# An attention stage of a fused transformer kernel: where the weight products, their loads, one transposition and the stacking transfers stand

## The chip, the cores and the metric

One Trainium2 chip, eight NeuronCores. Each core runs the same program on its own data: the four sequences of 512 tokens each go to two cores, which split only the last attention between them. The engines of a core are TensorE (PE), VectorE (DVE), ScalarE (ACT), GpSimd (POOL) and SyncE (SP); each runs its own list of instructions in order and waits on semaphores. The time is that of the slowest core, in microseconds (us) of device time, from a launch to its end.

## The reference

Eight residual blocks on a state of 512 tokens by 128 channels for each sequence:

```python
x = x + attn_a0(layernorm(x))     # 16 heads of 8 channels, q and k normalised per head
x = x + local(layernorm(x))       # six layers: windowed attention (16 heads of 64) and a gated MLP
x = x + attn_b0(layernorm(x))     # 16 causal heads of 8, through a latent of 32
x = x + local(layernorm(x))       # the same six layers, same weights
x = x + linear_attn(layernorm(x)) # feature map, no softmax
x = x + swiglu(layernorm(x))
x = x + attn_b1(layernorm(x))     # 16 causal heads of 8
x = x + swiglu(layernorm(x))
```

What matters here is the first line and one property of the second. In a local layer the attention's output is `softmax(...) @ (z @ Wv) @ Wo`; the kernel multiplies `Wv` and `Wo` of each head into one matrix beforehand. These are the products of this text: six layers, 16 heads each, computed once, during the first attention, and kept in a DRAM buffer (`wvo_scratch`) from which both local blocks load them.

## The kernel before

Every part of the model is a stage: five generators, one for each engine, that yield after each step `k`. A weaver runs the steps in an order written out by hand, with guests joined into hosts at given steps (`INTO_NORM` and the like). Within an engine the order of the code is the order of execution; there is no scheduler.

**The three softmax attentions.** `small_attention(core, "norm")` is the first, `small_attention(core, "latent")` the third block, `split_attention` the seventh. Queries and keys of 8 channels are cut into three bfloat16 pieces (`cut_pieces`, L1475 and L1480), and the nine products of pieces are computed as one matmul of 72 rows, "stacked" operands `qs` and `ks`. The first four heads (`BUILT`) are stacked by matmuls with picking matrices (`build`, L1299) and copied out by ACT (queries, `keep_built`, L1497) and DVE (keys, L1594). The other twelve heads are stacked by DMA in three groups of four (`STACK_HEADS`): the pieces are stored to DRAM (`store_cut`, L1136) and read back with repetition (`stack_keys`, L1149, `stack_queries`, L1142). Rows that nothing stacks must hold ones or zeros, so POOL clears `ks` (`set_ones`, L1205) and `qs` (L1218) at the stage's first step.

Step `k` (0 to 15) then computes the scores of head `k` in four pieces (L1340, three PSUM banks in turn) and DVE reduces each to row maxima (L1653). Nine steps later (`LAG`) the head's scores are computed again, turned and with the maxima subtracted (L1363), and ACT takes the exponential into a ring of eight slots of `pt` (L1554).

**The products.** The first six slots of that ring hold, before heads need them, each layer's `Wv` and `Wo` (`load_weights`, L1158 and L1159) and then its products. One layer has three parts: TURN (PE transposes `Wv` in eight pieces, L1424, ACT copies them out, L1467), LOWER and UPPER (16 matmuls each, L1439; ACT copies them to the slot, L1572 and L1575). A TURN waits for the UPPER copy of the layer before it, as both use PSUM banks 3 and 4; the first turned scores wait for the last UPPER copy (`made_act`). The list that places the 18 parts in steps is

```python
PRODUCT_STEPS = [1, 2, 2, 3, 3, 4, 4, 5, 5, 6, 6, 6, 7, 7, 7, 8, 8, 8]
```

in the order TURN, LOWER, UPPER of layer 0, then of layer 1, and so on. Within a step PE does its scores first, then its turned scores, then preparation, building and products.

**Two more pieces that move.** At step 3 PE transposes nine small columns of per-layer constants out of `layer_rows` (L1293) into a PSUM bank and DVE copies them to `core.ffc` (L1716 to L1719). `layer_rows` is loaded by SP at the end of its step -15 (L1196, L1197), behind all the stacking. In that same step ACT waits until all cut pieces are stored; only the latent attention has stacking to issue there.

## Time and profile before

| | us |
|---|---|
| three runs | 1180.85, 1182.62 (median), 1184.41 |
| profiled execution, its own time | 1186.52 |
| its span on core 0, the slowest core | 1184.7 |
| spans of the eight cores | 1173.5 to 1184.7 |
| first attention, up to its last residual addition | 0 to 133.8 |
| first local block | 133.8 to 566 |
| latent attention | 566 to 638 |
| second local block | 638 to 1075 |
| linear attention, MLP, last attention, MLP (joined) | 1075 to 1184.7 |

The span runs from the first to the last instruction of the core; the profiled execution's own time holds 1.8 us around it. The granted clock is the share of TensorE's full 2.4 GHz that was let through in a stretch: 1.00 is 2.4 GHz, 0.50 is 1.2 GHz.

### The profile page before, as it was taken

The numbers are of one execution on the slowest core, as the hardware profiler recorded it, in microseconds if no ns is written. First come the engines' busy times: TensorE is split into PE (matmuls) and PEld (weight loads), VectorE is DVE, ScalarE is ACT, GpSimd is POOL, SyncE is SP. The second block draws the span as 40 slices with busy tenths as digits, with TensorE's granted clock in tenths as the row PEclk, the third lists the DMA queues.
The fourth block names the chain that finished last, engine by engine and source line by source line (L and its number), as shares of the span: only waits on it lengthen the run. The fifth ranks groups of instructions, "written<-read, shape, count | busy, mean of one in ns | idle before, by whom it ended". The sixth has DMA issues, their size and how long they took to land.

```text
span 1184.7 us, 35247 instructions; the slowest of 8 cores (1173.5 to 1184.7 us)
## 1 busy us (share of the span) xinstructions
PE 1059.4 (89%) x14448; PEld 620.3 (52%) x14466; DVE 859.5 (73%) x1486; ACT 874.1 (74%) x2234; POOL 607.5 (51%) x504
## 2 busy tenths in 40 slices
PE   5579689999999899996787899999999999967797
PEld 2342235666656556665442356666566665644354
DVE  6354368888898799883583788888988889834362
ACT  4268368999989889996354689999999998954344
POOL 3002067767776876671130777677767676620020
PEclk9799899999999999997698999999999999978787
DMA  8272202011020200000115020111102000000020
GB/s 248 75 257 90 89 2 73 2 56 38 20 74 27 74 2 20 3 2 1 59 30 178 1 74 2 56 38 27 67 20 74 10 25 2 2 25 15 1 59 5
DMA packets 28480, 56.97 MB, mean 48 GB/s; under 512 B 4140, under 2 KB 20506, under 8 KB 24480
## 3 DMA queue, kind: packets, MB, share of 16 engines
q1 hardware_dynamic: 27264, 47.83, 12.8%
q10 hardware_dynamic: 1056, 6.88, 1.5%
q8 instruction: 115, 1.88, 0.7%
q14 instruction: 45, 0.37, 0.1%
HBM read 46.00 MB, written 8.59 MB: 46 GB/s over the span
## 4 chain that ended last, share of the span: by engine, by line
PE 51%; DVE 8%; ACT 4%; issue 2%; ACTq 0%; DVEq 0%; POOL 0%
PE ps L482 9%; PE ps L527 8%; PE ps L516 5%; PE ps L543 5%; PE ps L488 2%; PE ps L583 2%; PE ps L577 2%; PE ps L570 2%; PE ps L497 2%; PE ps L561 1%; PE ps L557 1%; DVE ssq L823 1%; DVE rb L817 1%; DVE nm L1653 1%; PE ps L2051 1%
## 5 line engine op out<-in xcount | busy, mean ns | idle before, releaser
L413 POOL TENSOR_TENSOR ra<-ra,rb 128x1024 f32<-128x1024 f32 x96 | 226.7, 2361 | 105.5 <-DVE rb L817 105.5
L527 PE MATMUL ps<-wvo,z 128*32 128x512 f32 x1536 | 213.1, 604 | 2.9 <-ACT vs L659 2.9
L482 PE MATMUL ps<-wq,z 128*128 128x512 f32 x384 | 185.4, 606 | 11.4 <-DVE rb L817 6.9
L424 POOL TENSOR_TENSOR qkr<-ra,inv 128x1024 f32<-128x1024 f32 x96 | 182.9, 1905 | 12.8
L680 ACT ACTIVATE pr<-ps,neg 128x64 f32<-128x64 f32 x768 | 167.8, 345 | 4.0 <-DVE neg L792 4.0
L809 DVE TENSOR_TENSOR ra<-ps,rope 128x1024 f32<-128x1024 f32 x96 | 116.9, 1218 | 71.8 <-ACT sq L651 71.8
L659 ACT ACTIVATE vs<-ps 128x512 f32<-128x512 f32 x192 | 112.8, 588 | 55.7 <-PE ps L527 55.2
L817 DVE TENSOR_TENSOR rb<-ps,rope 128x1024 f32<-128x1024 f32 x96 | 116.3, 1212 | 0.0
L823 DVE TENSOR_REDUCE ssq<-sq 128x16 f32<-128x1024 f32 x96 | 116.0, 1208 | 0.0
L516 PEld LDWEIGHTS ps<-kt,qt 64*32 64x32 f32 x6144 | 89.9, 107 | 46.9 <-ACT ps L687 31.3
L651 ACT ACTIVATE sq<-ps 128x1024 f32<-128x1024 f32 x96 | 97.9, 1020 | 21.5 <-PE ps L482 21.3
L432 POOL TENSOR_TENSOR pn<-pr,rden 128x512 f32<-128x512 f32 x96 | 100.2, 1044 | 17.8 <-DVE rden L798 17.5
L516 PE MATMUL ps<-kt,qt 64*32 64x64 f32 x6144 | 105.4, 218 | 2.2 <-DVE kt L828 2.2
L543 PE MATMUL ps<-vs,pt 128*32 128x128 f32 x2976 | 105.4, 279 | 0.0
L482 PEld LDWEIGHTS ps<-wq,z 128*128 128x128 f32 x384 | 66.8, 194 | 66.0 <-issue 52.0
L543 PEld LDWEIGHTS ps<-vs,pt 128*32 128x32 f32 x2976 | 79.4, 111 | 11.7 <-issue 1.9
L792 DVE TENSOR_REDUCE neg<-ps 128x8 f32<-128x512 f32 x96 | 65.7, 684 | 26.9 <-PE ps L516 26.8
L417 POOL TENSOR_SCALAR ssq<-ssq 128x16 f32<-128x16 f32 x96 | 23.4, 244 | 119.8 <-DVE ssq L823 119.5
L1653 DVE TENSOR_REDUCE nm<-ps 128x1 f32<-128x512 f32 (+3 forms) x128 | 65.5, 580 | 24.2 <-PE ps L1340 13.4
L832 DVE TENSOR_REDUCE den<-pr 128x8 f32<-128x512 f32 x96 | 65.3, 680 | 5.0 <-ACT pr L680 3.6
L838 DVE STREAM_TRANSPOSE pt<-pn 128x512 f32<-128x512 f32 x96 | 67.7, 706 | 1.4
L1231 POOL CAST mcut<-mf 16x128 bf16<-16x128 f32 x8 | 2.3, 282 | 126.4 <-ACT mf L1491 126.4
(318 smaller groups left out, 2023.4 us busy)
## 6 DMA issues: line engine op xcount, KB each, us to landing
wvo<-wvo_scratch SPq DMA_DIRECT2D x12, 1024.0 KB, 5.8
wq<-in_L_ffn_Wqkv SPq DMA_DIRECT2D x12, 1024.0 KB, 6.2
wvo_scratch<-pt ACTq DMA_DIRECT2D x6, 1024.0 KB, 5.6
w<-in_L_ffn_W SPq DMA_DIRECT2D x12, 341.0 KB
pt<-in_L_ffn_Wqkv SPq DMA_DIRECT2D x6, 512.0 KB, 8.3
pt<-in_L_ffn_Wo SPq DMA_DIRECT2D x6, 512.0 KB, 8.9
w<-in_L_ffn_W SPq DMA_DIRECT2D x12, 128.0 KB
ks<-norm_pieces SPq DMA_DIRECT2D x9, 96.0 KB
```

Source lines behind the costliest of these rows:

```text
L413: pool.tensor_tensor(ra[:, m % 2, :, :], ra[:, m % 2, :, :], rb[:, :, :], ALU.add).then_inc(sum_done.sem, 1)
L424: pool.tensor_tensor(qkr[:, m % 2, :, :].rearrange("p s (h c) -> p (s h) c", c=HD), ra[:, m % 2, :, :].rearrange("p s (h c) -> p (s h) c", ...
L432: pool.tensor_tensor(pn[:, m % 2, :, :], pr[:, m % 2, :, :], rden[:, m % 2, :, None].to_broadcast([P, 8, KEYS]), ALU.mult).then_inc(pn_don ...
L482: pe.matmul(PJ[:, qk, :], z[:, tile_cols(n)], wq[l % 2][:, at:at + 512], start=True, stop=True).then_inc(pj_ready.sem, 1)
L516: last = pe.matmul(SB[32 * j:32 * j + 32, at:at + KEYS], qt[rows, m % 2, (2 * i + p) * TB + w, :], kt[rows, 4 * up + 2 * i + p, t * P + w ...
L527: last = pe.matmul(VP[32 * j:32 * j + 32, :], z[:, w * WIN:w * WIN + WIN], wvo[l % 2][:, j, :], start=True, stop=True)
L543: last = pe.matmul(PO[32 * w:32 * w + 32, t * P:t * P + P], pt[:, m % 2, i * TB + w, half, :], vs[:, v, 2 * up + i, :], start=up == 0 and ...
L659: act.activation(vs[:, w, :, :].rearrange("p u c -> p (u c)"), VP, ACT.Copy).then_inc(v_kept.sem, 1)
L680: last = act.activation(pr[:, m % 2, i, :], SB[:, i * KEYS:i * KEYS + KEYS], ACT.Exp, bias=neg[:, m % 2, i:i + 1])
L809: dve.tensor_tensor(ra[:, m % 2, :, :].rearrange("p s (h c) -> p s h c", c=HD), both, table, ALU.mult)
L817: dve.tensor_tensor(rb[:, :, :].rearrange("p s (h e c) -> p s h e c", h=8, e=2), swapped, table, ALU.mult).then_inc(rope_done.sem, 1)
L823: dve.tensor_reduce(ssq[:, m % 2, :], sq[:, :, :].rearrange("p s (h c) -> p (s h) c", c=HD), AX.X, ALU.add).then_inc(ss_done.sem, 1)
```

## The change

- In all three attentions PE builds head 0 from all its pieces and only then head 1; before, the two heads alternated within each piece.
- In the norm and latent attentions queries and keys are stored in two buffers in the layout in which they are read back (the last attention did so already): two stores a piece in place of one, one transfer for the queries of a group in place of three, three for the keys as before.
- In the norm attention POOL begins its clearings only after DVE has made the picking matrices.
- The weights of layers 3 to 5 are loaded after the first, second and third group of stacks, not at the start.
- The 18 product parts take other steps: TURN of a layer goes into the step of the products before it.
- The constants are transposed at step 10, not 3.

```diff
+FFC_STEP = 10
-PRODUCT_STEPS = [1, 2, 2, 3, 3, 4, 4, 5, 5, 6, 6, 6, 7, 7, 7, 8, 8, 8]
+PRODUCT_STEPS = [1, 2, 2, 2, 3, 3, 4, 5, 5, 5, 6, 6, 6, 7, 7, 7, 8, 8]
...
-    loads = 2 * PARTS
+    loads = 1 + PARTS
-    pieces = nc.dram_tensor(f"{kind}_pieces", (2, PARTS, P, SEQ), BF16, kind="Internal").ap()
+    query_pieces = nc.dram_tensor(f"{kind}_query_pieces", (PARTS, SD, SH, SEQ), BF16, kind="Internal").ap()
+    key_pieces = nc.dram_tensor(f"{kind}_key_pieces", (SD, PARTS, SH, SEQ), BF16, kind="Internal").ap()
...
-        return 2 * s + h + 1 if h < 2 else 2 * h + s + 1
+        return 2 * h + s + 1
...
-            sp.dma_start(pieces[:, p].rearrange("s r t -> r s t"), cut[:, p, :, :]).then_inc(cut_stored.sem, 16)
+            sp.dma_start(query_pieces[p].rearrange("c h t -> (c h) t"), cut[:, p, 0, :]).then_inc(cut_stored.sem, 16)
+            sp.dma_start(key_pieces[:, p, :, :], cut[:, p, 1, :]).then_inc(cut_stored.sem, 16)
...
+            queries = query_pieces[:, :, STACK_HEADS[i], :].rearrange("p c h t -> (p c) (h t)")
+            sp.dma_start(qs[0][0:STACK, STACK_HEADS[i], :].rearrange("r h t -> r (h t)"), queries[:, None, :].to_broadcast([SLOT, PARTS, queries.shape[1]])).then_inc(ld_stack[i].sem, 16)
...
+            keys = key_pieces[:, :, STACK_HEADS[i], :].rearrange("c e h t -> (c e) (h t)")
             for p in range(PARTS):
...
+                sp.dma_start(ks[0][SLOT * p:SLOT * p + SLOT, STACK_HEADS[i], :].rearrange("r h t -> r (h t)"), keys).then_inc(ld_stack[i].sem, 16)
...
-                for l in range(DEPTH):
+                for l in range(DEPTH - len(STACK_HEADS)):
                     load_weights(l)
...
                 for i in range(len(STACK_HEADS)):
                     stack_keys(i)
                     if i < SP_QUERIES:
                         stack_queries(i)
+                    if kind == "norm":
+                        load_weights(DEPTH - len(STACK_HEADS) + i)
...
+                if kind == "norm":
+                    pool.wait_ge(picks_made.sem, PICKS)
                 set_ones(0)
...
-                if k == 3:
+                if k == FFC_STEP:
+                    pe.wait_ge(max_kept.sem, max_kept.at(FFC_STEP // 4))
                     pe.wait_ge(ld_small.sem, ld_small.at(16 * 4))
...
-                        for h in built_at(k):
-                            build(h, p, s)
+                        build(0, p, s)
+                for s in range(2):
+                    for p in range(PARTS):
+                        build(1, p, s)
...
-                    if kind == "norm" and g == 0:
+                    if kind == "norm" and g == FFC_STEP // 4:
                         pe.wait_ge(ffc_kept.sem, ffc_kept.at(1))
...
-            if kind == "norm" and k == 3:
+            if kind == "norm" and k == FFC_STEP:
                 dve.wait_ge(prep_pe.sem, prep_pe.at(2))
```

ACT's `stack_queries` of the latent attention changes as SP's does, the building order and `built_count` of `split_attention` as shown, and the counts of the semaphores follow. `into_small` is written anew; the steps at which guests join come out the same.

## Rows read from the trace of the kernel before

**Rows 1.** Cores view: span and mean granted clock of the slowest core.
```profile
core 0: 1184.7 us, clock 0.942
```

**Rows 2.** Windows: length, busy us (instructions) of PE, PEld, DVE, ACT, POOL, clock, DMA.
```profile
39.20:48.40 9.20, 0.05 (x1) 0.06 (x1) 1.32 (x3) 0.00 (x0) 0.00 (x0) 0.63 0.38 119
48.40:60.10 11.70, 9.41 (x55) 6.50 (x55) 2.98 (x8) 3.40 (x5) 1.67 (x5) 0.56 0.00 0
...
71.50:77.10 5.60, 4.49 (x48) 3.20 (x48) 2.47 (x5) 3.15 (x5) 0.09 (x1) 1.00 0.84 272
```

**Rows 3.** Timeline, first 21 us: start, duration, instruction, idle time before it.
```profile
3.11 3.51 POOL L1205 MEMSET ks<- 128x4096 f32 x1
...
4.29 0.30 SPq L1166 DMA_DIRECT2D gb_rows<-in_L_attn_a_k_beta  x1
...
4.83 1.93 DVE L1608 CAST ident<-ident 128x128 bf16<-128x128 f32 x1
...
6.68 3.61 POOL L1218 MEMSET qs<- 64x4096 f32 x1
6.69 4.25 DVE L1612 TENSOR_SCALAR xn<-xt,moments,rstd 128x128 f32<-128x128 f32 x4
...
10.86 0.40 DVE L1617 TENSOR_REDUCE pt<-raw 128x32 f32<-128x256 f32 x1
...
12.37 0.29 DVE L1685 COPY pick_keys<-ident 128x144 bf16<-128x144 bf16 x1
...
19.99 0.55 DVE L1697 TENSOR_SCALAR xf<-x,gb 128x512 f32<-128x512 f32 x1
```

**Rows 4.** Timeline, 21 to 34 us: the stores, the building and the first product part.
```profile
21.05 0.48 SPq L1159 DMA_DIRECT2D pt<-in_L_ffn_Wo  x1
...
25.02 0.62 PE L1299 MATMUL ps<-cut,pick_keys 128*72 128x512 bf16 x2
...
26.71 2.48 DVE L1653 TENSOR_REDUCE nm<-ps 128x1 f32<-128x512 f32 x4
...
31.40 0.81 PE L1299 MATMUL ps<-cut,pick_keys 128*72 128x512 bf16 x3
...
32.54 1.07 ACT L1497 ACTIVATE qs<-ps 72x512 bf16<-72x512 f32 x2 [6.12 <-DMA norm_pieces<-cut]
...
33.23 1.07 PE L1424 MATMUL ps<-ident,pt 128*128 128x128 f32 x8 [1.02 <-issue]
```

**Rows 5.** Timeline, 35 to 83 us: product parts, and the first turned scores.
```profile
35.62 2.06 PE L1439 MATMUL ps<-pt,out 64*128 64x128 f32 x32
...
37.80 1.03 ACT L1575 ACTIVATE pt<-ps 128x1024 f32<-128x1024 f32 x1
...
71.47 1.04 PE L1424 MATMUL ps<-ident,pt 128*128 128x128 f32 x8
...
77.07 1.04 PE L1424 MATMUL ps<-ident,pt 128*128 128x128 f32 x8
...
82.58 0.38 PE L1363 MATMUL ps<-qs,ks 128*128 128x512 bf16 x1 [1.30 <-ACT pt L1575]
```

**Rows 6.** Timeline, 48 to 50 us: the transposed constants and DVE's first copy.
```profile
48.35 1.19 PE L1293 MATMUL ps<-ident,layer_rows 6*128 6x6 f32 x9 [9.17 <-DMA layer_rows<-in_L_ffn_b]
...
49.58 0.19 DVE L1716 COPY ffc<-ps 128x30 f32<-128x30 f32 x1 [9.06 <-PE ps L1293]
```

**Rows 7.** DMA issues: queue, number, size of each, median us to landing.
```profile
pt<-in_L_ffn_Wqkv SPq DMA_DIRECT2D x6, 512.0 KB, 8.3
...
xt<-in_L_attn_a_x SPq DMA_DIRECT2D x1, 256.0 KB, 2.8
```

**Rows 8.** Timeline of DVE in the latent attention and in the last one.
```profile
584.08 1.28 DVE L1594 CAST ks<-ps 72x512 bf16<-72x512 f32 x2 [3.84 <-PE ps L1299]
...
590.26 3.27 DVE L1653 TENSOR_REDUCE nm<-ps 128x1 f32<-128x512 f32 x8 [0.20 <-PE ps L1340]
...
1127.89 1.28 DVE L2156 CAST ks<-ps 72x512 bf16<-72x512 f32 x2 [1.21 <-PE ps L1944]
```

More of the change, by code:

```diff
@@ L1135, in store_cut, with stack_keys @@
             sp.wait_ge(piece_cut.sem, piece_cut.at(2 * p + 2))
[L1136 removed]
+            sp.dma_start(query_pieces[p].rearrange("c h t -> (c h) t"), cut[:, p, 0, :]).then_inc(cut_stored.sem, 16)
+            sp.dma_start(key_pieces[:, p, :, :], cut[:, p, 1, :]).then_inc(cut_stored.sem, 16)
         def stack_queries(i):
[L1139 to L1140 removed]
+            queries = query_pieces[:, :, STACK_HEADS[i], :].rearrange("p c h t -> (p c) (h t)")
+            sp.dma_start(qs[0][0:STACK, STACK_HEADS[i], :].rearrange("r h t -> r (h t)"), queries[:, None, :].to_broadcast([SLOT, PARTS, queries.shape[1]])).then_inc(ld_stack[i].sem, 16)
+        def stack_keys(i):
+            keys = key_pieces[:, :, STACK_HEADS[i], :].rearrange("c e h t -> (c e) (h t)")
             for p in range(PARTS):
[L1142 to L1149 removed]
+                sp.dma_start(ks[0][SLOT * p:SLOT * p + SLOT, STACK_HEADS[i], :].rearrange("r h t -> r (h t)"), keys).then_inc(ld_stack[i].sem, 16)
         def maxima(g):
@@ L1458, in stack_queries @@
         def stack_queries(i):
-            heads = STACK_HEADS[i]
-            queries = pieces[0].rearrange("e (c h) t -> c e h t", h=SH)[:, :, heads, :].rearrange("c e h t -> c e (h t)")
-            for p in range(PARTS):
-                act.dma_start(qs[0][SLOT * p:SLOT * p + SLOT, heads, :],
-                              queries[:, p, None, :].to_broadcast([SD, PARTS, queries.shape[2]])).then_inc(ld_stack[i].sem, 16)
+            queries = query_pieces[:, :, STACK_HEADS[i], :].rearrange("p c h t -> (p c) (h t)")
+            act.dma_start(qs[0][0:STACK, STACK_HEADS[i], :].rearrange("r h t -> r (h t)"), queries[:, None, :].to_broadcast([SLOT, PARTS, queries.shape[1]])).then_inc(ld_stack[i].sem, 16)
         def keep_turned(l):
@@ L1760, in small_attention @@
         e.leave(16 * loads)
-    cut_stored.leave(16 * PARTS * BATCH)
+    cut_stored.leave(16 * 2 * PARTS * BATCH)
     for e in ld_m:
@@ L1877, in built_count @@
     def built_count(h, s):
-        return 2 * s + h + 1 if h < 2 else 2 * h + s + 1
+        return 2 * h + s + 1
     def sync(sp):
@@ L1956, in build_heads @@
                             pe.wait_ge(rest_left.sem, rest_left.at(s + 1))
-                        for h in built_at(k):
-                            build(h, p, s)
+                        build(0, p, s)
+                for s in range(2):
+                    for p in range(PARTS):
+                        build(1, p, s)
                 return
```

20 lines of the change are left out of this document (5 added, 15 removed).

## The prediction, made before the changed kernel ran

> **What bounds the kernel now.** I read the cores first: core 0 is the slowest, and its trace is the one argued from [rows 1]. The change touches the first attention almost alone, so the windows of its stretches come next. Between 39.2 and 48.4 us PE, ACT and POOL do next to nothing: PE is busy 0.05 us of 9.2. In the 11.7 us behind it PE works at a granted clock of 0.56, while the same kind of work later has 1.00 [rows 2]. The timeline says what is waited for: the transposition of the constants stands in PE's list at step 3, and PE sits 9.17 us until `layer_rows` lands, the last transfer behind 18 stacking transfers [rows 6]. ACT and DVE have nothing, as all they do comes from PE.
>
> The timeline then gives the chain from there to the end of the attention. The first turned scores start at 82.58, just after the last UPPER copy, so the 18 product parts set that time; from there on scores, maxima and exponentials run their course, and nothing in it depends on when it began [rows 5]. So the attention's end, at which the first local block waits, moves with three things: when the first TURN starts (33.23) [rows 4], how long the chain of products takes (82.58 - 33.23 = 49.35), and what is put into the steps after it. All of the 1051 us behind the attention move along: they wait on semaphores of this chain and on loads that are issued at its steps.
>
> **The change part by part.**
>
> *Clearings after the picks.* In the first 11 us DVE is held. A cast of 128 x 128 takes 1.93 us and ends at 6.76, just after the clearing of `ks` ended at 6.62; four scalings then take 4.25 and end 0.6 us after the clearing of `qs` ended at 10.29 [rows 3]. Without the clearings these take tenths of a microsecond, and DVE comes to the weights of the projection (L1617, at 10.86) as soon as they are loaded. The last of these loads is issued at 4.29 [rows 3]; with the 2.8 us of the x load, also on a queue with little in it [rows 7], it lands at 7.1. L1617 waits for nothing else by then (scalings done by about 6.3: rstd is ready about 5.4, and each takes some 0.2). Gain 10.86 - 7.0 = 3.9 us. Bounds: 0, if that load only arrived at 10.8 (the trace doesn't show it), and 4.6, if it was there when the scalings end. I take 3.9, since the load was issued before any large weight.
>
> The clearings now run behind the picks, which end at 12.66 on the old clock. 3.51 + 3.61 us later, at about 19.85, they are done; the first use of what they cleared is at 24.9. DVE's next operation of the kind that was held is `xf` at 19.99 [rows 3], so it is just free. The Trainium skill (SBUF — State Buffer, "Who interferes with whom") states that a copy, cast or tensor_scalar of DVE and a GpSimd operation exclude each other for a whole instruction, whoever starts first. By that rule a clearing that ends 0.3 us later than I work out would hold `xf` for that long, and the sum would be 18.2 instead of 18.5; the rows agree with the rule at 6.76.
>
> *Head 0 before head 1.* The keys of head 0 wait for the last cut as before (25.02). Head 1's six matmuls now follow; one more costs 0.2 us (0.81 for three, 0.62 for two) [rows 4], five more 1.05. DVE's two copies fill 25.4 to 26.7, and the second had its operand some 0.45 us before it began, so the first maximum (26.71) comes 0.6 later. Loss 0.6, in the DVE chain that feeds the scores of head 1 and the building of head 3.
>
> *Weights 3 to 5 behind the stacks, stores in two.* The SP queue had issued the sixth layer's weights at 21.05, and the stores behind them landed only at 32.5: ACT idles 6.12 us on them before copying heads 2 and 3 [rows 4]. With half of the weights gone the stores go to an empty queue: last cut at 25.0, two issues of about 0.5, landing 2.8, so 28.8; ACT needs to be free at about 29.1. So the first TURN no longer waits for ACT, but stands behind the building of head 3, issued at 31.40 and 0.6 later in the change: 32.7 instead of 33.23 [rows 4]. Gain 0.5 (the 0.6 of head 1 is in it). Bounds: if the stores take the 8.3 us that loaded queues show [rows 7], ACT is free at 34.3 and the gain becomes a loss of 1.7; 2.6, if head 3's building isn't what it waits for.
>
> *The product parts.* Layer 0 shows what a layer costs when its TURN is followed by four scores: from TURN to LOWER 35.62 - 33.23 = 2.39, from LOWER to the end of the UPPER copy 38.83 - 35.62 = 3.21, together 5.60 [rows 4, 5]; and from the last copy to what waits for it 82.58 - 82.43 = 0.15. The new list has TURN of layer 1 right behind the UPPER of layer 0, and so for 3, 4 and 5, so the six layers run at 5.6 + 0.15 each: 34.5. Two extras: TURN 2 stands behind step 4's scores and its transposition of maxima (0.25), and step 8 has such a transposition between TURN 5 and LOWER 5 (0.4). Sum 35.2, all at clock 1.00, where before layer 1's parts ran at 0.56. Gain 49.35 - 35.2 = 14.15. This holds the 9.17 us, and 5 us from the low clock and from parts that stood behind another step's scores. Bounds: 5.4 and 6.1 a layer, 16 and 12 (the period between two TURNs now is 77.07 - 71.47 = 5.60 [rows 5], at a clock of 1.00 [rows 2]).
>
> What is late next: layer 3's weights. SP asks for them after the first stacks, about 31 on the old clock, and TURN 3 wants them at 32.7 + 17.6 = 50.3; 19 us of cover against 8.3 [rows 7]. Layers 4 and 5, each one stack group and 1 MB later, are wanted 5.8 us apart. The first stack group, needed at step 4 (43.3), has 12 us. The maxima of step 4 are the next item in SP's list; the turned scores want them 20 us later. None of it is on the path.
>
> *The constants at step 10.* Nine transpositions (1.19 us at the low clock) and four DVE copies of at most 0.19 [rows 6] now lie in steps where DVE's maxima, 2.48 us a head [rows 4], set the pace. PE runs ahead of DVE by two or three pieces, so the transpositions are covered; without that cover they cost 0.6 to 1.2. The copies aren't: they overlap each other by half, 0.4. Loss 0.4, bounds 0.2 and 1.9.
>
> *The latent attention.* There PE builds at the low clock, and head 0's keys were copied only when all twelve matmuls were near their end (584.08). Now DVE copies them about 2 us earlier, and head 1's copy, which the maxima wait for, 0.2 earlier. ACT issues two transfers in place of six before it copies heads 2 and 3, which frees 0.2 before the third head's maxima [rows 8]. From there DVE sets the pace. Gain 0.4, bounds 0 and 1.5.
>
> *The last attention.* The keys' copies start with the cut as before (1127.89) [rows 8]; head 1's six matmuls delay the building of head 2 by about 0.1. Loss 0.1, at most 0.6.
>
> **Sum.** 3.9 + 0.5 + 14.15 - 0.4 + 0.4 - 0.1 = 18.45 us off the profiled execution's 1186.52: 1168.1. The median of the runs lies 3.9 below that execution, so 1164.2; I say 1164.
>
> **The rivals.**
>
> *The start isn't earlier.* The last small load arrives no earlier than DVE was free anyway, or the projection waits for something else. For it: no row shows that load's landing. Against: its place in the queue. 18.45 - 3.9 = 14.5; 1168.
>
> *Late loads take the place of the wait.* Layers 3 to 5 are asked for behind 1.7 MB of stacks, with the DRAM stores and products of other layers beside them. If TURN 3 to 5 together wait as long as PE waited for `layer_rows`, 9.2 us of the gain go: 1173. It decides from a landing of 19 us after the request; the median is 8.3 [rows 7].
>
> *The products run at the low clock (the other side).* If PE's clock stays at 0.56 through the chain, as it did behind the stall [rows 2], a layer's matmuls and scores on the path (about 3.9 of 5.6 us) double: 9.5 a layer, 22 us more than forecast, 1190 in the profiled execution and 1187 in the median, 0.3% above. It decides from 8.7 us a layer, where nothing is gained. Against it: at the same work in 71.5 to 77.1 PE is busy 4.49 of 5.60 and granted 1.00, and the long idle that came before the fall is what the change removes. The Trainium skill (TensorE: Matmul & The Clock Gate, "HAM oscillation") describes loops in which waits between short groups of matmuls throw the clock back each round, which is this rival's mechanism.
>
> *The change doesn't do what it says.* PE waits as long for something else at step 4: the remainder of 18.45 - 9.2 and less; 1176 to 1183.
>
> **How the numbers follow.** The forecast (1164) has 0.72, with a range of its own from 1160 to 1168; the start not earlier 0.12; late loads 0.07; the low clock 0.03; the change undone in part 0.06. A measurement of this kernel can't tell less than 0.3%, 3.5 us, from no change. Faster by more than that: the first three and half of the last, 0.94; same 0.03; slower 0.03. The range of 1158 to 1171 holds the first two cases and takes in the bounds of the start (0 to 4.6), of the chain (12 to 16) and of the constants; it leaves out the rest, about 0.16.
>
> **What would show it.** Right: no wait of PE on `layer_rows`; L1617 near 7 us; the first TURN near 28.8; TURNs 5.6 to 6.0 apart at clock 1.00; the first turned scores near 64; the last residual addition of the first attention near 116; the two local blocks as long as before. Wrong: a wait of a TURN on a load, of step 4 on a stack, a clock under 0.8 between 30 and 64, or DVE still held after 5 us.

## The result, and the profile after

The changed kernel takes 1166.07 us (median of four runs, 1165.14 to 1170.82) against 1183.51 us (1180.85 to 1185.17) for the kernel before on the same chip: a ratio of 0.986, with a 95% interval of 0.984 to 0.988. The forecast was 1164, in a range from 1158 to 1171. The profiled execution took 1170.82 us; its slowest core is core 3, with a span of 1169.0 (core 0 with 1184.7 before, [rows 1]). All rows of after below are of this execution, and of core 3 where no other core is named.

The page of after, its span, PE's busy time and the chain that ended last:

```profile
span 1169.0 us, 35260 instructions; the slowest of 8 cores (1157.2 to 1169.0 us)
...
PE 1058.2 (91%) x14466; PEld 620.4 (53%) x14466; DVE 854.9 (73%) x1486; ACT 875.1 (75%) x2234; POOL 607.3 (52%) x504
...
PE 52%; DVE 8%; ACT 4%; issue 2%; DMA 1%; SPq 0%; DVEq 0%; ACTq 0%; POOL 0%
```

The DMA share of 1% in the chain is one wait for `qs<-latent_query_pieces`, which comes up again below.

**Where the time came from.** The reader should read the changed stage as a row of distances between a few instructions that both kernels have, and take them on all eight cores, as a single core hides what differs among them. Each number of this table is the mean over the eight cores of one profiled execution, in us; the instants behind it are the starts of those instructions in the timeline, and for the end of the attention the end of its last residual addition.

| distance | before | after | gained |
|---|---|---|---|
| start to DVE's first reduction of the projection's weights | 10.87 | 7.19 | 3.7 |
| from there to the first maximum | 15.51 | 17.10 | -1.6 |
| first maximum to first TURN | 7.42 | 5.32 | 2.1 |
| first TURN to first turned scores | 48.68 | 34.62 | 14.1 |
| first turned scores to the end of the attention | 50.48 | 50.79 | -0.3 |
| latent attention, first addition of `z` to the last residual addition | 72.02 | 72.85 | -0.8 |

From the end of the attention to the first addition of `z` it takes 429 to 432 us in both, 1.0 less on the mean after; behind the latent attention it takes 2.2 more (538.8 to 546.1 before, 540.0 to 548.7 after). The mean span falls from 1178.6 to 1162.7, by 15.9.

*Start.* DVE in the first 17 us, and the clearing of `qs`, the last of the two that the change put behind the picks:

```profile
5.24 0.21 DVE L1611 CAST ident<-ident 128x128 bf16<-128x128 f32 x1
5.91 1.11 DVE L1615 TENSOR_SCALAR xn<-xt,moments,rstd 128x128 f32<-128x128 f32 x4 [0.46 <-ACT rstd L1508]
7.27 0.42 DVE L1620 TENSOR_REDUCE pt<-raw 128x32 f32<-128x256 f32 x1 [0.25 <-DMA gb_rows<-in_L_attn_a_k_beta]
...
16.21 0.55 DVE L1700 TENSOR_SCALAR xf<-x,gb 128x512 f32<-128x512 f32 x1
```
```profile
12.76 3.51 POOL L1221 MEMSET qs<- 64x4096 f32 x1
```

The cast fell from 1.93 to 0.21 us and the scalings from 4.25 to 1.11 [rows 3]. The reduction now waits 0.25 us for the small load, which was taken as the next limit, and starts 3.6 us earlier. The clearings end at 16.27, just as `xf` starts, and on this core nothing is held. On four of the eight cores `xf` is held: it has not ended before the clearing has, and takes 0.61, 1.18, 1.35 and 1.35 us on cores 0, 2, 6 and 7, where 0.55 is its own time. On core 7 the clearing of `qs` ends at 16.61:

```profile
15.54 1.35 DVE L1700 TENSOR_SCALAR xf<-x,gb 128x512 f32<-128x512 f32 x1
```

*Building.* TensorE up to the scores of head 0, then windows of 2 us (length, busy us with instructions of PE, PEld, DVE, ACT and POOL, granted clock, DMA share, GB/s):

```profile
20.64 0.64 PE L1303 MATMUL ps<-cut,pick_queries 128*72 128x512 bf16 x1 [0.38 <-ACT cut L1478]
21.24 0.64 PE L1303 MATMUL ps<-cut,pick_keys 128*72 128x512 bf16 x1
21.68 1.49 PE L1303 MATMUL ps<-cut,pick_queries 128*72 128x512 bf16 x3
22.95 1.28 PE L1303 MATMUL ps<-cut,pick_keys 128*72 128x512 bf16 x3
```
```profile
18.00:20.00 2.00, 0.96 (x3) 0.33 (x3) 1.90 (x4) 1.48 (x4) 0.00 (x0) 1.00 0.54 171
20.00:22.00 2.00, 1.62 (x4) 0.51 (x4) 0.61 (x2) 1.78 (x3) 0.00 (x0) 0.62 0.56 157
22.00:24.00 2.00, 2.00 (x6) 0.88 (x5) 0.61 (x1) 0.80 (x2) 0.00 (x0) 0.52 0.56 174
```

The last cut's keys are built at 21.24; the same core had them at 24.46 before (core 0 at 25.02, [rows 4]), so up to here 3.2 us are gained. But a matmul takes 0.64 us, three take 1.28 to 1.49 where such three took 0.81 [rows 4], and the granted clock is near 0.5, the lower level of 1.2 GHz. In 18 to 20 us only three matmuls had run. The first maximum comes at 24.89:

```profile
24.89 2.46 DVE L1656 TENSOR_REDUCE nm<-ps 128x1 f32<-128x512 f32 x4
```

and before it came at 26.16 on this core: 1.3 of the 3.2 us are left. Cores 2, 6 and 7 kept a clock of 1.00 in these windows, and have 16.11 us from the reduction to the first maximum, the hold of `xf` included; cores 0, 1, 3, 4 and 5 fell to about 0.5, and have 17.23 to 18.02.

*Stores and products.* ACT's copy of head 2's queries, the first, second and last TURN, the first turned scores, and the window of the chain:

```profile
26.83 0.59 ACT L1500 ACTIVATE qs<-ps 72x512 bf16<-72x512 f32 x1 [2.55 <-PE ps L1303]
```
```profile
30.20 1.04 PE L1430 MATMUL ps<-ident,pt 128*128 128x128 f32 x8
...
35.91 1.07 PE L1430 MATMUL ps<-ident,pt 128*128 128x128 f32 x8 [1.30 <-ACT pt L1578]
...
59.01 1.07 PE L1430 MATMUL ps<-ident,pt 128*128 128x128 f32 x8 [1.30 <-ACT pt L1578]
...
64.82 0.38 PE L1369 MATMUL ps<-qs,ks 128*128 128x512 bf16 x1 [0.98 <-ACT pt L1578]
```
```profile
28.00:64.00 36.00, 28.24 (x280) 19.91 (x280) 20.51 (x35) 18.34 (x27) 3.35 (x10) 1.00 0.96 244
```

ACT waits for the matmuls, no longer 6.12 us for the stores [rows 4]. The wait on `layer_rows` is gone [rows 6]; TURNs follow each other by 5.71 to 5.84 us (one pair at 5.60 in [rows 5]), at a clock of 1.00 where [rows 2] had 0.56, and the first turned scores come at 64.82 (82.58 in [rows 5]). The chain is 34.62 long on this core, and 34.61 to 34.64 on all eight. One number in the window should be kept in mind: the 16 DMA engines are 0.96 busy over these 36 us.

*Constants.* They now stand among the maxima of step 10:

```profile
68.53 0.74 PE L1297 MATMUL ps<-ident,layer_rows 6*128 6x6 f32 x9
```
```profile
69.64 0.18 DVE L1719 COPY ffc<-ps 128x30 f32<-128x30 f32 x1
...
69.96 3.66 DVE L1656 TENSOR_REDUCE nm<-ps 128x1 f32<-128x512 f32 x6
```

From 69.64 to the next maximum at 69.96 it is 0.32 us.

*Latent attention.* SP's and ACT's stacking transfers, then PE at step 4 and the window behind it:

```profile
563.87 1.23 SPq L1148 DMA_DIRECT2D ks<-latent_key_pieces  x3
565.14 0.83 SPq L1143 DMA_DIRECT2D qs<-latent_query_pieces  x1
```
```profile
563.89 2.02 ACTq L1466 DMA_DIRECT2D qs<-latent_query_pieces  x2
```
```profile
574.65 0.29 PE L1345 MATMUL ps<-cmask,ident 128*128 128x128 bf16 x1 [3.88 <-DMA qs<-latent_query_pieces]
```
```profile
574.00:578.00 4.00, 3.35 (x17) 1.75 (x18) 2.28 (x5) 0.27 (x1) 0.94 (x3) 0.50 0.45 99
```

Seven cores wait here, for 0.73 to 3.88 us; before it was seven cores for 1.01 to 1.82. Behind the wait the clock falls to about 0.5 on six cores, on four before. This core's latent attention takes 74.91 us instead of 71.81.

Two things moved, and both have to be counted from the first addition of `z`. PE reaches step 4 after 25.65 us, 26.12 before (mean of the cores that wait): 0.5 earlier. SP's first stacking transfer goes out after 18.55, 17.34 before (mean of eight): 1.2 later, and the queries land after 28.45, 27.61 before: 0.8 later. SP stands at this transfer until the last store of the pieces has landed. Its waits on core 3 (us in total, times, longest), before and after:

```profile
SPq L1189 <- DMA latent_pieces<-cut: 1.8, 1, 1.8
```
```profile
SPq L1188 <- DMA latent_key_pieces<-cut: 2.4, 1, 2.4
```

On that core the cuts end at 15.01 and 15.12, but three stores are issued by 15.39 and six by 16.08. So the two stores a piece put off the stacking.

### The profile page after: what moved, and what is told of

Its sections match the earlier page's. It is cut to its first block, busy times and chain, and to the rows that moved or that the text cites. A ratio compares the mean times of both kernels' runs of the same rounds, so it can differ in the third digit from the quotient of the medians.

```text
span 1169.0 us, 35260 instructions; the slowest of 8 cores (1157.2 to 1169.0 us)
## 1 busy us (share of the span) xinstructions
PE 1058.2 (91%) x14466; PEld 620.4 (53%) x14466; DVE 854.9 (73%) x1486; ACT 875.1 (75%) x2234; POOL 607.3 (52%) x504
## 4 chain that ended last, share of the span: by engine, by line
PE 52%; DVE 8%; ACT 4%; issue 2%; DMA 1%; SPq 0%; DVEq 0%; ACTq 0%; POOL 0%
PE ps L482 9%; PE ps L527 9%; PE ps L516 5%; PE ps L543 5%; PE ps L488 2%; PE ps L583 2%; PE ps L577 2%; PE ps L570 2%; PE ps L497 2%; PE ps L561 1%; PE ps L557 1%; DVE ssq L823 1%; DVE rb L817 1%; DMA qs<-latent_query_pieces 1%; PE ps L2056 1%
## 5 line engine op out<-in xcount | busy, mean ns | idle before, releaser
L432 POOL TENSOR_TENSOR pn<-pr,rden 128x512 f32<-128x512 f32 x96 | 100.2, 1043 | 17.6 <-DVE rden L798 17.5
L488 PEld LDWEIGHTS ps<-ident,qkr 128*128 128x128 f32 x384 | 42.4, 141 | 47.8 <-issue 38.6
```

Source lines behind the costliest of these rows:

```text
L432: pool.tensor_tensor(pn[:, m % 2, :, :], pr[:, m % 2, :, :], rden[:, m % 2, :, None].to_broadcast([P, 8, KEYS]), ALU.mult).then_inc(pn_don ...
```

## The experiments

Three questions were open. Which parts of the change carry the gain, as the prediction split it? Is the low clock at 20 us what made the order of heads 0 and 1 cost more than was forecast? And what does the latent attention wait for? A kernel's ratio is to the kernel before, with its 95% interval. The first four ran beside each other, and so did the second and the third four.

### The constants alone

The kernel before, with this edit, and with DVE's copies and the wait for them moved along:

```diff
-                if k == 3:
+                if k == FFC_STEP:
+                    pe.wait_ge(max_kept.sem, max_kept.at(FFC_STEP // 4))
                     pe.wait_ge(ld_small.sem, ld_small.at(16 * 4))
...
```

> The kernel before with one part of the change alone: the constants are transposed at step 10, not at step 3. Theory (the stall on layer_rows is the largest single part, and only it): PE no longer waits 9.2 us, the products chain from the first TURN to the first turned scores falls from 49.3 us to about 40.5 (9.2 gained, 0.4 given back by the later copies), the first turned scores come near 74, the time is about 8.5 us below the kernel before (near 1175). Rival (the wait hides another one, on the stacks or on layers' weights queued ahead of layer_rows): PE waits at step 4 for a stack instead, and under 4 us are gained (above 1179). Second rival (the low clock behind the stall goes with the stall, so the chain also gets its 5 us from the full clock): chain near 36, time near 1170.

Ratio 0.9902 (0.9876 to 0.9927): some 11.6 us. The chain is 36.1 long on the mean of the cores; on core 3:

```profile
35.19 1.78 PE L1426 MATMUL ps<-ident,pt 128*128 128x128 f32 x8 [2.99 <-issue]
...
49.24 1.06 PE L1426 MATMUL ps<-ident,pt 128*128 128x128 f32 x8 [1.21 <-ACT pt L1577]
...
71.67 0.38 PE L1365 MATMUL ps<-qs,ks 128*128 128x512 bf16 x1 [0.98 <-ACT pt L1577]
```

Its windows on this core:

```profile
34.00:40.00 6.00, 4.81 (x34) 3.23 (x36) 2.48 (x4) 2.15 (x4) 0.00 (x0) 0.72 0.29 87
40.00:46.00 6.00, 4.54 (x47) 2.94 (x44) 2.69 (x5) 3.49 (x6) 0.00 (x0) 1.00 0.48 139
```

The clock is 1.00 from 40 us on. The theory's chain of 40.5 us falls and the second rival holds: the stall took the clock with it. Without it 12.6 of the 14.1 us of the chain come back, the 9.2 of the wait [rows 6] and over 3 behind it, where the clock had been 0.56 [rows 2], with the list of steps unchanged.

### Heads 0 and 1 alternate again

The changed kernel with, in the first attention only:

```diff
-        return 2 * h + s + 1
+        return 2 * s + h + 1 if h < 2 and kind == "norm" else 2 * h + s + 1
...
-                        build(0, p, s)
-                for s in range(2):
+                        for h in ((0, 1) if kind == "norm" else (0,)):
+                            build(h, p, s)
+                for s in range(2 if kind != "norm" else 0):
```

> The changed kernel, but in the first attention the six matmuls of heads 0 and 1 alternate again as before the change, and both heads' matmuls of a cut follow that cut. Theory (TensorE is left with three matmuls per cut where it had six, its granted clock falls to 0.5-0.6 between 18 and 24 us, and head 1's six matmuls then run behind the last cut at that clock): the clock stays at 1.00 up to the first TURN on every core, the first maximum comes 1.4 to 2.0 us earlier on the cores where the clock had fallen (near 23 on core 3) and at most 0.5 earlier on core 6, and the time falls by 1 to 2 us. Rival (the order alone costs what the prediction said, 0.6, and the rest of the late maximum is another wait): first maximum 0.6 earlier on all cores, time within 0.7 us of the changed kernel. Second rival (the order of heads was worth something: key copies of head 0 start earlier): slower by up to 1 us.

Windows of its core 3, and the first maximum:

```profile
18.00:20.00 2.00, 1.57 (x6) 0.44 (x6) 1.91 (x4) 1.48 (x4) 0.00 (x0) 1.00 0.57 174
20.00:22.00 2.00, 1.50 (x6) 0.29 (x4) 0.84 (x2) 2.00 (x5) 0.00 (x0) 1.00 0.59 174
22.00:24.00 2.00, 1.32 (x6) 0.59 (x7) 2.00 (x5) 0.45 (x1) 0.00 (x0) 1.00 0.48 147
```
```profile
22.73 2.48 DVE L1657 TENSOR_REDUCE nm<-ps 128x1 f32<-128x512 f32 x4
```

Six matmuls in 18 to 20 us where after has three, and the clock is 1.00 in these windows on all eight cores. From the reduction to the first maximum it takes 15.44 to 15.80 us, as before the change (14.97 to 15.85). Part of this range is the start of `xf`, so like must be set against like. Cores whose `xf` was held by the clearing have 15.44 to 15.46 here (2, 4, 5, 7), and 16.11 in the changed kernel where the clock stayed: the order alone costs 0.66, which is what the prediction said. Core 3 here and core 1 there have their `xf` 9.08 and 9.14 us behind the reduction, and 15.80 and 18.02 to the first maximum: of these 2.2 us the clock has some 1.5. The least is on core 0 with 17.23 against 15.45, 1.1 for the clock. The theory holds for the stage. The expected fall of the time does not show: ratio 0.9852 (0.9832 to 0.9873). In this execution the queries of the latent attention held core 1 for 5.09 and core 5 for 3.97 us; that this is the reason isn't shown, as the slowest core, 3, waited 2.98.

### The clearings at once

```diff
-                if kind == "norm":
-                    pool.wait_ge(picks_made.sem, PICKS)
                 set_ones(0)
```

> The changed kernel, but GpSimd clears ks and qs at once and not behind the picks. Theory (DVE and a clearing exclude each other, so the cast and the four scalings are held again until 6.8 and 10.9 us): L1620's reduction comes at 10.8 instead of 7.1, everything behind it 3.6 us later, the time 3.6 us above the changed kernel. Rival (what counted was the small load that lands near 7.1 and the chain has slack further on): the reduction is late but the first maximum moves by under 1.5 us, time within 1.5. Second rival: DVE is held less because another order of the picks results, nothing changes.

DVE on core 3:

```profile
5.24 1.52 DVE L1609 CAST ident<-ident 128x128 bf16<-128x128 f32 x1
6.69 4.25 DVE L1613 TENSOR_SCALAR xn<-xt,moments,rstd 128x128 f32<-128x128 f32 x4
10.86 0.40 DVE L1618 TENSOR_REDUCE pt<-raw 128x32 f32<-128x256 f32 x1
```

The reduction is back at 10.86 to 10.87 on all eight cores, the first maximum 4.0 us later on their mean, and the ratio 0.9893 (0.9875 to 0.9911), some 4 us above the changed kernel. The theory holds; no core's `xf` is held here. One core, 5, stood 5.24 us at its sixth TURN for layer 5's weights, which no core of after did.

### The old list of steps

```diff
-PRODUCT_STEPS = [1, 2, 2, 2, 3, 3, 4, 5, 5, 5, 6, 6, 6, 7, 7, 7, 8, 8]
+PRODUCT_STEPS = [1, 2, 2, 3, 3, 4, 4, 5, 5, 6, 6, 6, 7, 7, 7, 8, 8, 8]
```

> The changed kernel with the old list of steps for the eighteen product parts (the change's title names the new list). Theory (the list is of little worth once PE doesn't stand at layer_rows, as a step's scores are put between two product parts at one or two more places): the chain from first TURN to first turned scores grows by 0.5 to 2 us from 34.6, time +0.5 to +2. Rival (each product part that stands behind another step's scores costs 2 us or more, which is where the 5 us beyond the stall came from): chain near 39.5, time +5. Second rival (the order is worth nothing): within 0.3 us.

Ratio 0.9881 (0.9861 to 0.9902), some 3 us above the changed kernel. The chain is 35.29 to 35.31 on five cores, 0.7 more than with the new list, as the theory has it. On the other three it is 38.8 to 40.8, and there the sixth TURN waits 1.8 to 3.4 us for layer 5's weights. Whether the list or chance made those late isn't told apart here.

### Queries of the latent attention, all by SP

```diff
-    SP_QUERIES = len(STACK_HEADS) if kind == "norm" else 1
+    SP_QUERIES = len(STACK_HEADS)
```

> The changed kernel, but in the latent attention SP issues all three stacked query transfers, each behind the keys of its group, and ACT none (as the first attention has it). Theory (the queries of group 0 wait behind ACT's two transfers of 72 rows each for groups that are needed later, so that the scores of step 4 stand 2 to 3.9 us): PE's wait at step 4 of the latent attention falls under 1.2 us on all cores, the attention's length from 70.3-74.9 to at most 71 on all cores, the time 2 to 4 us below the changed kernel. Rival (the transfer of 72 rows is slow in itself, as it is read from other addresses than the three of 24 rows): the wait of 2 to 3.9 us stays, time within 0.7 us. Second rival (SP issues the later groups late, and steps 8 or 12 wait for them): step 4 is fed, the wait appears there, time within 1 us or above.

The wait at step 4 is gone on six cores, and 0.35 and 1.08 on the others; the latent attention takes 70.1 to 71.2 us on every core, 70.4 on the mean. For the stage the theory holds. Ratio 0.984 (0.9797 to 0.9883); runs of 1161.1, 1161.7, 1163.7, and one of 1172.9 in which core 3 alone was 9 us behind the others (it has no trace). The interval takes in the changed kernel, so the fall of the time isn't shown by the slowest core. Both rivals fall: the single transfer of 72 rows is not slow, and no later step waits.

### Three transfers in place of one

In the latent attention each group's queries move in three transfers of 24 rows again, on SP as on ACT:

```diff
+            for p in range(PARTS):
+                act.dma_start(qs[0][SLOT * p:SLOT * p + SLOT, STACK_HEADS[i], :].rearrange("r h t -> r (h t)"), queries[SD * p:SD * p + SD, None, :].to_broadcast([SD, PARTS, queries.shape[1]])).then_inc(ld_stack[i].sem, 16)
```

> The changed kernel, but in the latent attention each group of queries is stacked by three transfers of 24 rows again, on the engines that issued them before. Theory (what is late is group 0 behind the bytes of groups 1 and 2, whatever number of transfers carries them; bytes ahead of it are the same): PE's wait at step 4 stays at 2 to 3.9 us on most cores, time within 1 us of the changed kernel. Rival (with three transfers the first bytes of groups 1 and 2 were asked for later, as ACT spends time on each issue, and so came behind group 0): the wait falls to the 1.0 to 1.8 us of the kernel before, the time falls by 1 to 2.5 us.

The waits are between the two answers: none on one core, 1.40 to 2.77 on seven; ratio 0.9886 (0.9854 to 0.9919), some 3 us above the changed kernel where the theory had 1 at most, with overlapping intervals. What decides lies in two distances from SP's first stacking transfer, one to the end of PE's wait and one to its start:

| kernel (cores that wait) | queries of group 0 landed after | PE was there after |
|---|---|---|
| before (7) | 9.90 to 10.57 | 8.57 to 8.91 |
| after (7) | 7.84 to 10.78 | 6.90 to 7.30 |
| three transfers (7) | 9.72 to 10.66 | 7.89 to 8.33 |
| all by SP (2) | 7.34, 8.11 | 6.99, 7.03 |

With one transfer or three the queries land after 9.9 and 10.1 on the mean: there is no difference of note. Counted from SP's first stacking transfer PE comes 1.7 us earlier than before (8.76 to 7.08 on the mean), but 1.2 of that is the transfer, which goes out later in the changed kernels; from the first addition of `z` it is the 0.5 given above. With three transfers ACT spends longer on issuing, copies heads 2 and 3 later, and PE is some 1.0 later and waits 0.8 less. So the theory of the queue holds, and the rival's smaller wait is no gain. No run took back the two stores a piece alone; that they put off the stacking is read from the rows. In the kernel with the constants alone, which has the old stores, the stacking starts at 17.43, and in all twelve traces with the new ones at 18.4 to 18.6 on the mean.

### All weights first

```diff
-                for l in range(DEPTH - len(STACK_HEADS)):
+                for l in range(DEPTH):
                     load_weights(l)
...
-                    if kind == "norm":
-                        load_weights(DEPTH - len(STACK_HEADS) + i)
```

> The changed kernel, but all six layers' weights are loaded at the start, ahead of the stores of the cuts. Theory (the stores land late behind the weights and ACT waits for them before it copies heads 2 and 3): ACT stands 4 to 6 us at 24 to 30 us, the stacks are issued 3 to 5 us later, and the first TURN comes up to 1 us later; time +0.5 to +2. Rival (nothing of it is on the path, as the first TURN stands behind the building of head 3 either way): first TURN within 0.2 us, time within 0.5. Second rival (the late weights cost the products something): faster by 0.5 or more.

Ratio 0.9907 (0.9892 to 0.9922): 6 us above the changed kernel, more than any theory gave. On core 7 ACT and the first TURN read:

```profile
35.26 1.08 ACT L1498 ACTIVATE qs<-ps 72x512 bf16<-72x512 f32 x2 [11.34 <-DMA norm_key_pieces<-cut]
```
```profile
35.96 1.94 PE L1428 MATMUL ps<-ident,pt 128*128 128x128 f32 x8 [6.23 <-issue]
```

The first TURN comes at 33.2 to 36.9, as late as before the change (31.9 to 35.0), though the first maximum is early. The stores land no earlier than before, though the cuts are ready earlier; without the moved weights the 3.7 us of the clearings are lost here.

### The constants early

```diff
-                if k == FFC_STEP:
-                    pe.wait_ge(max_kept.sem, max_kept.at(FFC_STEP // 4))
+                if k == 3:
                     pe.wait_ge(ld_small.sem, ld_small.at(16 * 4))
...
```

> The changed kernel, but the constants are transposed at step 3 as before the change. Theory (layer_rows now stands behind nine stack transfers and three layers' weights, PE waits for it at step 3 and the products chain with it): PE waits 8 to 13 us, the granted clock falls behind the wait, the chain from first TURN to first turned scores grows from 34.6 to 45-50, time +9 to +14. Rival (fewer and larger stack transfers and stores land so early that layer_rows does too, so the move alone was needless): wait under 3 us, time within +3.

Ratio 1.001 (0.9994 to 1.0025): all of the gain is gone. On core 1:

```profile
52.21 1.20 PE L1296 MATMUL ps<-ident,layer_rows 6*128 6x6 f32 x9 [13.62 <-DMA layer_rows<-in_L_ffn_b]
```
```profile
40.00:48.00 8.00, 0.00 (x0) 0.00 (x0) 0.00 (x0) 0.00 (x0) 0.00 (x0) 0.58 0.98 224
48.00:54.00 6.00, 1.79 (x15) 1.77 (x17) 0.40 (x4) 0.00 (x0) 0.00 (x0) 0.50 0.12 36
54.00:66.00 12.00, 10.38 (x91) 7.48 (x89) 5.03 (x9) 5.65 (x9) 1.67 (x5) 0.82 0.23 90
```

The chain grows from 34.6 to between 49.8 and 51.7; on this core 13.6 are the wait, and behind it the clock stands at 0.50 and then 0.82 on the way back. The theory's mechanism holds and its size was too small: the time rises by some 18 us, not by 14 at most.

### The changed kernel again, and three repairs

> The changed kernel once more, beside the three kernels of this group, as their measure: 1166 us, between 1164 and 1171. By the theory on the products' late loads (the sixth layer's weights are asked for at 39 us and wanted at 59, with no cover on some cores in some executions) its runs spread upwards, by up to 6 us, more than those of the kernel with the weights asked for by need.

Ratio 0.9853 (0.983 to 0.9876), 1166.07, runs from 1162.7 to 1172.7. In its trace no TURN waits for weights, so late weights aren't the reason of the spread here. Its slowest core, 1, is 9.3 us above the mean of the eight. It has the longest wait for the queries, 4.33 us, but its latent attention is only 2.7 longer than the mean; its first attention ends 2.0 later, and the other stretches have the remaining 4.6. So the queries are a part of it.

The next has ACT ask for the queries of group 0, and SP for the later groups:

```diff
-    SP_QUERIES = len(STACK_HEADS) if kind == "norm" else 1
+    SP_GROUPS = (0, 1, 2) if kind == "norm" else (1, 2)
...
-                    if i < SP_QUERIES:
+                    if i in SP_GROUPS:
...
-                for i in range(SP_QUERIES, len(STACK_HEADS)):
+                for i in range(len(STACK_HEADS) - len(SP_GROUPS)):
```

> The changed kernel, but in the latent attention ACT asks for the queries of group 0 and SP for those of groups 1 and 2, each behind the keys of its group; the number of transfers on each queue is one and five instead of two and four. Theory (what counts is that nothing that is needed later was asked for ahead of group 0): the wait at step 4 falls to at most 0.5 us on all cores, the latent attention lasts under 71 us, the time is 2 to 4 us below the changed kernel, as with SP alone or better. Rival (two queues that work at once take the rate from each other, and only a single queue cures it): the wait stays above 1.5 us on most cores, the time within 1 us of the changed kernel.

Ratio 0.9832 (0.9817 to 0.9847), 1164.65, runs from 1162.9 to 1165.7. No core waits for queries any more; four wait 0.35 to 0.81 for keys, a little over the theory's 0.5. Core 1 has its query transfer on ACT, and at step 4 waits only for DVE:

```profile
564.34 1.21 ACTq L1466 DMA_DIRECT2D qs<-latent_query_pieces  x1
```
```profile
571.87 0.22 PE L1345 MATMUL ps<-cmask,ident 128*128 128x128 bf16 x1 [0.35 <-DVE nm L1656]
```

The latent attention takes 70.4 us on the mean, as with SP alone. So two queues at once are no harm; what harmed was the order of the bytes. The Trainium skill states (DMA: Bandwidth & Descriptors, "Issuing engines are not separate DMA queues") that transfers which different engines start run on the same 16 DMA engines and interleave. The traces agree: where nothing else is asked for first, all of group 0 has landed 8.1 us after SP's first stacking transfer at the latest (8.00 here, 8.11 with SP alone); in after, where ACT asked for a later group 1.25 us ahead of it, it took up to 10.8.

The two repairs together, alternating heads and all queries by SP:

> The two repairs together: heads 0 and 1 alternate again in the first attention, and SP issues all queries of the latent attention. Theory (the two losses lie in different stages and both are on the path): first maximum 22.5 to 23.4 us on all cores, no wait over 1.2 us at step 4 of the latent attention, the time 3 to 5 us below the changed kernel, near 1162. Rival (what one core gains is taken back by whatever core is last, so they don't add): no faster than the kernel with SP's queries alone, 1161 to 1164.

Ratio 0.9836 (0.982 to 0.9853), 1164.96. Both stages are mended on every core: first maximum at 22.6 to 23.5, latent attention 69.8 to 70.3. Yet the time is that of one repair alone. Two cores, 2 and 7, now stand 2.42 and 2.98 us at the sixth TURN for weights, but the slowest core of this execution is 0, which has no such wait. Nothing here shows the two gains to add in the time.

Last, layers 3 and 4 asked for behind the first stack group and layer 5 behind the second:

```diff
-                        load_weights(DEPTH - len(STACK_HEADS) + i)
+                        for l in ((3, 4), (5,), ())[i]:
+                            load_weights(l)
```

> The two repairs together, and the late weights asked for by need: layers 3 and 4 behind the first stack group, layer 5 behind the second, so that the sixth layer's weights are asked for some 6 us earlier, ahead of the third stack group, which is wanted last. Theory (the wait of 2 to 5 us at the sixth layer's TURN that single cores show is a late load, and costs the whole program as the slowest core sets the time): no TURN waits on its weights on any core; time as with the two repairs or 0.5 to 2 us below, with less spread upwards. Rival (the bytes that are moved ahead push the second stack group back): step 8 waits for its stack, the chain of products grows above 35 us, time +1 to +3.

Ratio 0.9831 (0.9816 to 0.9846), 1165.07. The theory falls: four cores wait 1.5 to 4.4 us at the sixth TURN, more than with the order of the change, and two of them, 1 and 5, another 4.2 and 3.0 us at turned scores for the rows of maxima (`mcut`). On core 7, SP's issues, then PE, and the time from issue to landing of its three loads of this kind:

```profile
30.23 6.84 SPq L1148 DMA_DIRECT2D ks<-norm_key_pieces  x3
...
38.55 0.43 SPq L1158 DMA_DIRECT2D pt<-in_L_ffn_Wo  x1
```
```profile
60.57 1.97 PE L1432 MATMUL ps<-ident,pt 128*128 128x128 f32 x8 [4.38 <-DMA pt<-in_L_ffn_Wo]
```
```profile
DMA to landing us min/median/max: 11.9/15.7/22.0
```

Three issues on SP that took 1.24 us at 25 take 6.84 here, so the request is only 0.4 us earlier than on the same core in the order of the change (38.94), and the load takes 22 us to land. The DMA engines are full from 34 to 52 us (share 0.94 to 1.07 here), and on these cores an order of requests doesn't make room. On the other four cores the request is 0.9 to 4.1 us earlier, the load lands within 12.2 to 17.6 us, and no TURN waits.

None of the last three beats the changed kernel by more than the measurement tells: 0.9831 to 0.9836 against 0.9853, with overlapping intervals. The gain is shown in the stages, and in the mean of the eight cores over all runs of this group: 1160.7 us for the changed kernel (1158.6 to 1161.6), 1158.7, 1158.1 and 1158.1 for the three repairs. That is 2.0 to 2.6 us less, which the slowest core hides.

## Why the prediction held, and where it did not

*Clearings after the picks: held, but for `xf`.* Forecast 3.9 and the reduction near 7; measured 3.7, at 6.90 to 7.61, and it waits for the small load as worked out. The run with early clearings gives the 4 us back. That `xf` is just free came out on four cores of eight; the others lost 0.06 to 0.80 us there, 0.3 on the mean, which the sum had at nothing. The rule of the Trainium skill that the forecast weighed (SBUF — State Buffer, "Who interferes with whom") fits both: with the clearings at once, the four scalings again take 4.25 us, and 1.11 without, and the held `xf` ends just behind the clearing.

*Head 0 before head 1: the first missed term.* It was forecast as "Loss 0.6", from instructions at a clock of 1.00. The order does cost that, 0.66. What the step left out is that three matmuls per cut instead of six leave PE with less to do, and that the clock may then not stay: on five cores it fell to about half, and the loss was 1.8 to 2.2 us. The rival of the low clock came nearest to it, but it was put on the products, where the clock stayed at 1.00. Its price was too high as well: at 0.56 its 3.9 us a layer grow by 3.1 and don't double, which makes some 18 us and not 22.

*Weights and stores: held in the sum, undersized alone.* The first TURN was forecast at 28.8 and came at 28.33 to 30.53, 29.6 on the mean; the differences are the start of the reduction and the clock of the step before. From the first maximum to the TURN the forecast has 5.4, and it is 5.32 on every core. On the mean this gains 2.1, as the other cores stood longer there before than core 0 with its 6.52; so the 0.5 from the reduction to the first TURN came out on the mean (22.92 to 22.42), with 1.0 more lost in front of the maximum and 1.0 more gained behind it. That is luck: on core 0, which the prediction reads, these two come to a loss of 0.2. But the 0.5 us that this edit was given is what it adds beside the others. Undone, with the others in place, it costs 4.7 us at the first TURN: two edits each needed the other.

*Products: held.* 35.2 forecast, 34.62 measured; a gain of 14.15 against 14.1, at a clock of 1.00, TURNs 5.7 to 5.8 apart. The split is now known: the moved constants bring 12.6, the list of steps 0.7, and the remaining 0.8 was not taken apart (with the constants alone moved, the clock is 0.72 around the first TURN, whose eight transpositions take 1.78 us).

*Late loads: not in the two traces of the changed kernel, but near.* The prediction had 19 us of cover against 8.3. The request for layer 5 came at 39.84 on core 3, TURN 5 at 59.01, and this load took 18.1 us to land: 1.1 us were to spare. In five of the eight other kernels that keep the constants at step 10 and the late weights, single cores waited 1.5 to 5.2 us. The durations came from [rows 7], when the queue carried less per microsecond. What fills the DMA engines is that these weights now go out among the stacks and the stores of the products: from 34 to 52 us the share is 1.05 on core 3, and 0.40 and 0.51 on the same core with the constants alone and with all weights first, two kernels that run the products in 36 us too.

*Constants at step 10: held.* 0.4 forecast, 0.32 measured.

*Latent attention: the second missed term.* "Gain 0.4" became a mean loss of 0.8 and a loss of 3.1 on the slowest core. PE did come to step 4 earlier, by 0.5 us, about what was worked out. The step failed in that it let PE arrive earlier without asking when the queries land, although seven cores of before waited for them already, and in that it gave the two stores a piece no price here. They put off the stacking by 1.2 us, and the queries land 0.8 later: that is the mean loss. The 0.5 became wait, and behind the wait the clock fell on six cores instead of four. With group 0 asked for first, or all by SP, the stage takes 70.4 us, so the old wait was worth 1.6 us that no term counted.

*Last attention.* The forecast 0.1 can't be seen: the last 540 us of the cores differ by 8 us among each other in one execution, before the change as well (538.8 to 546.1).

*Sum.* Forecast 18.45. The terms measured on the cores' means give 3.7 - 1.6 + 2.1 + 14.1 - 0.3 - 0.8 = 17.2. Nearly all of what is missing, 1.2 us, is the latent attention; the loss in front of the first maximum was made up behind it. The medians differ by 17.4, but these are of the slowest core, and the two aren't one measure. The mean span of these two executions falls by 15.9, as the stretches outside the table lose another 1.2; over the six runs of the repeat and the eleven of the kernel before beside them the mean of the cores falls by 17.1, from 1177.7 to 1160.7. Which core is the slowest is decided behind the latent attention as well: core 3 lies 6.3 above the mean here, 4.0 of it there.

## What to carry to other kernels

When an edit lets an engine arrive earlier, look up what it meets there: if it waited before, even 1 us, the gain turns into a longer wait unless the transfer moves too, and a longer wait can cost the clock as well. Count the engine and the transfer from one instant that the edit doesn't move; counted from SP's first transfer, PE's 0.5 us looked like 1.7. Leaving fewer matmuls between two waits can cost more than their instructions, as it did here through the clock; read the granted clock of each core in windows as short as the edit. When loads are moved into another stage, work out their landing there, with that stage's DMA share, not from the old one. And read all cores before a term is taken from one.

## What the runs showed of the hardware that was not expected

- Cores of one execution, with the same instructions, part at the clock: with three matmuls per cut five cores fell to 0.50 to 0.74 at 20 to 24 us and three stayed at 1.00, and in the repeat seven fell; with six all eight stayed, in three kernels. The three that stayed are those whose `xf` was held longest, but with early clearings core 2 kept its clock without a hold, so why the cores part is open. The Trainium skill (TensorE: Matmul & The Clock Gate, "HAM oscillation — how this bites in real kernels") describes falls in a loop where PE waits for loads longer than each group of matmuls takes. Here the waits were short, 0.15 to 0.59 us on core 3 between 17.5 and 21.2 us, and the clock fell as well; so the trace agrees in the fall between groups, and not in the length of the waits.
- A load of a layer's `Wo`, 512 KB, took 7.2 to 10.6 us to land in the kernel before (core 0), and up to 22.0 us where the 16 DMA engines were busy throughout (core 7 of the last run, share 0.94 to 1.07).
- Issuing itself took longer where the DMA engines were full: three transfers of 96 KB were issued by SP in 1.24 us at 25 us (share 0.42 from 22 to 28), and in 6.84 and 9.82 us between 30 and 49 us (the same core, share 0.81 to 1.07).
- The transfer of 72 rows landed neither earlier nor later than three of 24 rows: after 9.9 and 10.1 us on the mean of the cores that wait.
- A `tensor_scalar` of 0.55 us that began 1.1 us before a clearing by GpSimd ended took 1.35 us (`xf` on core 7, in the kernel after).
